# FFN weight loads held back, bias rows replicated in DRAM, and the V bias moved to O's eviction, in a transformer block on eight cores

## The diff under test

The first six FFN weight loads wait for later points. The bias rows of the projection and the FFN lie in DRAM 128 times over and are read as plain blocks. V's bias, so far a ninth matmul with one row of ones, is added by ScalarE when it evicts O, as one bias for each partition, in four operations instead of one. The last two V tiles of the second half come after wo's eight products, and the attention units of the second half start two places later. The two outer Winograd operands of x are made in one VectorE operation. All Q weights load after the last convolution piece has been issued.

```diff
-DENSE += [("k", 1, i) for i in range(8)] + [("v", 1, i) for i in range(8)]
-DENSE += [("wo", 0, i) for i in range(8)] + [("pj", 0, i) for i in range(32)]
+DENSE += [("k", 1, i) for i in range(8)] + [("v", 1, i) for i in range(6)]
+DENSE += [("wo", 0, i) for i in range(8)] + [("v", 1, 6), ("v", 1, 7)]
+DENSE += [("pj", 0, i) for i in range(32)]
 DENSE += [("wo", 1, i) for i in range(8)] + [("pj", 1, i) for i in range(32)]
 G_SLOT0 = 16
-G_WO0 = 48
+G_SLOT1 = 50
...
-S_AT = {G_SLOT0 + 3 * u if u < 8 else G_WO0 + 3 * (u - 8): u for u in range(NU)}
+S_AT = {G_SLOT0 + 3 * u if u < 8 else G_SLOT1 + 3 * (u - 8): u for u in range(NU)}
...
     def xt_ap(dc, comp):
-        return xt[:, (dc * 4 + comp) * TH:(dc * 4 + comp + 1) * TH]
+        k = dc * 4 + (0, 2, 3, 1)[comp]
+        return xt[:, k * TH:(k + 1) * TH]
+
+    def xt_outer(dc):
+        return xt[:, dc * 4 * TH:(dc * 4 + 2) * TH].rearrange(
+            "p (k j) -> p k j", k=2)
...
-                    e.matmul(bank, raw_ap(16 + dc, half)[:, t * 128:
-                                                         t * 128 + 128],
-                             wvb[:, hec * 4096 + dc * 512:
-                                 hec * 4096 + dc * 512 + 512],
-                             start=(dc == 0), stop=False)
-                e.matmul(bank, ones1[:, :],
-                         bvb[0:1, hec * 512:hec * 512 + 512],
-                         start=False, stop=True).then_inc(sem["vt_t"], 1)
+                    mm = e.matmul(bank, raw_ap(16 + dc, half)[:, t * 128:
+                                                              t * 128 + 128],
+                                  wvb[:, hec * 4096 + dc * 512:
+                                      hec * 4096 + dc * 512 + 512],
+                                  start=(dc == 0), stop=(dc == 7))
+                mm.then_inc(sem["vt_t"], 1)
...
-            dst = ot[half][:, hh * 2048:(hh + 1) * 2048].rearrange(
-                "p (c f) -> p c f", c=4)[:, :, t * 128:(t + 1) * 128]
-            src = ps_o.rearrange("p (c f) -> p c f", c=4)
-            e.activation(dst, src, AF.Copy).then_inc(sem["oev_a"], 1)
+            for j in range(4):
+                hec = 4 * hh + j
+                act = e.activation(
+                    ot[half][:, hec * TH + t * 128:hec * TH + t * 128 + 128],
+                    ps_o[:, j * 128:(j + 1) * 128], AF.Identity,
+                    bias=bvs[:, hec:hec + 1], scale=1.0)
+            act.then_inc(sem["oev_a"], 1)
...
-            d = [xsb[:, k:k + T - 1:2] for k in range(4)]
+            d1, d2 = xsb[:, 1:T:2], xsb[:, 2:T + 1:2]
+            lo = xsb[:, 0:T].rearrange("p (j k) -> p k j", k=2)
+            hi = xsb[:, 2:T + 2].rearrange("p (j k) -> p k j", k=2)
             e.wait_ge(xs_ld[dc % NXS], 16 * (dc // NXS + 1))
-            e.tensor_sub(xt_ap(dc, 0), d[0], d[2]).then_inc(sem["xt_v"], 1)
-            e.tensor_add(xt_ap(dc, 1), d[1], d[2]).then_inc(sem["xt_v"], 1)
-            e.tensor_sub(xt_ap(dc, 2), d[2], d[1]).then_inc(sem["xt_v"], 1)
-            e.tensor_sub(xt_ap(dc, 3), d[1], d[3]).then_inc(sem["xt_v"], 1)
+            e.tensor_sub(xt_outer(dc), lo, hi).then_inc(sem["xt_v"], 1)
+            e.tensor_add(xt_ap(dc, 1), d1, d2).then_inc(sem["xt_v"], 1)
+            e.tensor_sub(xt_ap(dc, 2), d2, d1).then_inc(sem["xt_v"], 1)
...
-            if p == NSLOT:
-                e.dma_start(out=bvb[:, :], in_=bv_d).then_inc(sem["bv_ld"], 16)
-            if p == NPC - 3:
-                wq_load(0)
-        for q in range(1, 4):
+        e.wait_ge(sem["piece_t"], NPC - 7)
+        for q in range(4):
             wq_load(q)
         half_load(wkb, wk, 0, "wk0_ld")
...
         for n in range(32):
             c, g = n // 4, n % 4
-            if n < NWS:
-                e.wait_ge(sem["pj_t"], 32 + 4 * (n + 3))
+            if n < 2:
+                e.wait_ge(sem["pj_t"], 56 + 4 * n)
+            elif n < NWS:
+                e.wait_ge(sem["pj_v"], 64)
             else:
                 e.wait_ge(sem["wfr_t"], n - NWS + 1)
...
             e.dma_start(out=bias_b[k % 2][:, :],
-                        in_=bcast_rows(projb_d[c:c + 1, :])
+                        in_=projb_d[c, :, :]
...
             e.dma_start(out=bias_b[c % 2][:, :],
-                        in_=bcast_rows(ffnb_d[c:c + 1, :])
+                        in_=ffnb_d[c, :, :]
```

More of the change, by code:

```diff
@@ L36 @@
 OFF_SMALL = 768
-OFF_ONES1 = 1280
+OFF_BVS = 1280
 OFF_CONVB = 1536
@@ L47 @@
 OFF_ACCQ1 = 2208
-OFF_BVB = 2560
+OFF_BIASB = 2560
 REG1 = 4608
@@ L96, in bcast_inner @@
     return dataclasses.replace(ap2d, ap=[ap2d.ap[0], ap2d.ap[1], [0, reps]])
-def bcast_rows(row):
-    return dataclasses.replace(row, ap=[[0, 128], row.ap[-1]])
 def build_nc():
@@ L122, in build_nc @@
     bo_d = dt("bo", (128, WC))
-    projb_d = dt("projb", (NCH, 512))
-    ffnb_d = dt("ffnb", (NCH, 512))
+    projb_d = dt("projb", (NCH, 128, 512))
+    ffnb_d = dt("ffnb", (NCH, 128, 512))
     probs_d = dt("probs", (128, 2))
-    bv_d = dt("bv", (1, W1))
-    ones1_d = dt("ones1", (1, 128), BF16)
+    bv_d = dt("bv", (128, WC))
     mask_d = dt("mask4", (128, 512), BF16)
@@ L139, in build_nc @@
     mask4 = sb("mask4_s", OFF_MASK4, (128, 512), BF16)
-    ones1 = sb("ones1_s", OFF_ONES1, (1, 128), BF16)
+    bvs = sb("bvs", OFF_BVS, (128, WC), F32)
     convb = sb("convb_s", OFF_CONVB, (128, QC), F32)
@@ L159, in build_nc @@
     nmr_t = sb("nmr_t", OFF_SMALL + 384, (128, 16), F32)
-    bvb = sb("bvb", OFF_BVB, (1, W1), BF16)
     bias_b = [sb("bias_a", OFF_BIASA, (128, 512), F32),
-              sb("bias_b", OFF_BVB, (128, 512), F32)]
+              sb("bias_b", OFF_BIASB, (128, 512), F32)]
     junk = sb("junk", OFF_JUNK, (128, 512), BF16)
@@ L230, in build_nc @@
     sem = {n: nc.alloc_semaphore(n) for n in (
-        "const_ld", "bv_ld", "wk0_ld", "wk1_ld", "wv0_ld", "wv1_ld",
+        "const_ld", "wk0_ld", "wk1_ld", "wv0_ld", "wv1_ld",
         "wo0_ld", "wo1_ld", "at_ld", "xn0_ld", "xn1_ld", "bi0_ld", "bi1_ld",
@@ L296, in min_piece @@
             if oc == 0:
-                e.wait_ge(sem["xt_v"], 4 * NP * (g + 1))
+                e.wait_ge(sem["xt_v"], 3 * NP * (g + 1))
             elif g == 0:
@@ L414, in tensor_prog @@
                     e.wait_ge(sem["conv_v"], 44)
-                    e.wait_ge(sem["bv_ld"], 16)
                 e.wait_ge(sem["wv0_ld" if hec == 0 else "wv1_ld"], 16)
                 for dc in range(8):
-                    e.matmul(bank, raw_ap(16 + dc, half)[:, t * 128:
-                                                         t * 128 + 128],
-                             wvb[:, hec * 4096 + dc * 512:
-                                 hec * 4096 + dc * 512 + 512],
-                             start=(dc == 0), stop=False)
-                e.matmul(bank, ones1[:, :],
-                         bvb[0:1, hec * 512:hec * 512 + 512],
-                         start=False, stop=True).then_inc(sem["vt_t"], 1)
+                    mm = e.matmul(bank, raw_ap(16 + dc, half)[:, t * 128:
[4 more added lines that the diff above has]
+                mm.then_inc(sem["vt_t"], 1)
             elif kind == "wo":
@@ L940, in sync_prog @@
             if dc >= NXS:
-                e.wait_ge(sem["xt_v"], 4 * (dc - NXS + 1))
+                e.wait_ge(sem["xt_v"], 3 * (dc - NXS + 1))
                 e.wait_ge(sem["xp_a"], dc - NXS + 1)
@@ L949, in sync_prog @@
                         (bks, bk_d), (bos, bo_d), (probs, probs_d),
-                        (ones1, ones1_d), (idb, idb_d)):
+                        (bvs, bv_d), (idb, idb_d)):
                     e.dma_start(out=sbuf_t[:, :], in_=dram_ap
@@ L1043, in stage_inputs @@
         "bo": np.ascontiguousarray(arr("attn_bo").reshape(WC, 128).T),
-        "projb": np.ascontiguousarray(arr("attn_proj_b").reshape(NCH, 512)),
-        "ffnb": np.ascontiguousarray(arr("ffn_b").reshape(NCH, 512)),
+        "projb": np.ascontiguousarray(np.broadcast_to(
+            arr("attn_proj_b").reshape(NCH, 1, 512), (NCH, 128, 512))),
+        "ffnb": np.ascontiguousarray(np.broadcast_to(
+            arr("ffn_b").reshape(NCH, 1, 512), (NCH, 128, 512))),
         "probs": np.ascontiguousarray(
             np.repeat(arr("ffn_probs"), 16).reshape(2, 128).T),
-        "bv": np.ascontiguousarray(arr("attn_bv").reshape(1, W1)),
-        "ones1": np.ones((1, 128), BF16N),
+        "bv": np.ascontiguousarray(arr("attn_bv").reshape(WC, 128).T),
         "mask4": np.ascontiguousarray(np.tile(
```

## What the kernel has to compute

```python
# x: (4, 2048, 4096); every core takes half a sequence
c = conv1d(x, conv_w, width 3, 'SAME') + conv_b        # 4096 -> 3072
q, k, v = split(c, 3)                                  # 1024 each
qh = q @ wq + bq; kh = k @ wk + bk; vh = v @ wv + bv   # 16 heads of 64
p = softmax(mask(qh / 8 @ kh.T))                       # causal, blocks of 128 tokens
o = (p @ vh) @ wo + bo
x = layernorm(x + o @ proj_w + proj_b)                 # 1024 -> 4096
y = x @ W.T + b + ((x @ A.T) * probs) @ B              # 4096 -> 4096, rank 256 in all
return layernorm(x + y)
```

## Baseline

| | |
|---|---|
| time, median of 3 | 1551.21 us (1549.88 to 1551.94) |
| profiled execution | 1548.65 us; span of the slowest core 1547.1 us |
| busy share of the span | TensorE (PE) 95%, VectorE (DVE) 49%, ScalarE (ACT) 17% |
| 740 to 830 us: TensorE busy | 90.00 of 90.00 us, granted clock 1.00 |
| 945 to 1020 us: TensorE busy | 43.15 of 75.00 us, granted clock 0.81; DMA share 0.87, 181 GB/s |
| 1020 to 1095 us: TensorE busy | 73.63 of 75.00 us; DMA share 0.18 |
| chain that ended last, 948.60 us | DMA of `bias_b` for 25.62 us |
| the same chain, 990.94 us | DMA of `bias_a` for 26.80 us |

### Profiler output for the unedited kernel

One profiled execution on the slowest core, in us unless ns is written; L12 is line 12 of the kernel. 1 busy time (PEld: TensorE's weight loads), 2 busy tenths in 40 slices (PEclk: granted clock), 3 DMA queues, 4 the chain that ended last, 5 costly groups with the idle time before them and its releaser, 6 DMA issues.

```text
span 1547.1 us, 20110 instructions; the slowest of 8 cores (1531.0 to 1547.1 us)
## 1 busy us (share of the span) xinstructions
PE 1470.6 (95%) x7216; PEld 670.2 (43%) x7216; DVE 764.0 (49%) x1321; ACT 269.0 (17%) x687; POOL 141.8 (9%) x256
## 2 busy tenths in 40 slices
PE   5989999999999999999999998669999999999996
PEld 2434444444444444444443444325444444444442
DVE  5777666666657666663343975442121221121144
ACT  2222000000000000001463644212010010010034
POOL 1011111111111111112000000000000000000000
PEclk9999999999999999999999999889999999999998
DMA  8886777777767767769964356770426337337347
GB/s 206 216 217 118 114 113 114 115 116 115 113 112 115 116 115 115 114 111 155 176 109 117 104 170 119 169 161 1 70 54 122 67 58 122 59 64 123 55 155 281
DMA packets 64675, 188.19 MB, mean 122 GB/s; under 512 B 6594, under 2 KB 6722, under 8 KB 64578
## 3 DMA queue, kind: packets, MB, share of 16 engines
q0 software_dynamic: 42448, 130.04, 51.4%
q1 hardware_dynamic: 22130, 56.85, 10.9%
HBM read 300.12 MB, written 16.78 MB: 205 GB/s over the span
## 4 chain that ended last, share of the span: by engine, by line
PE 85%; DMA 9%; DVE 3%; issue 1%; ACT 1%; SPq 1%; ACTq 0%; DVEq 0%; POOLq 0%
PE psB L313 19%; PE psA L313 18%; PE psB L481 14%; PE psA L481 14%; PE psA L440 5%; DMA xs<-xT 4%; PE psA L406 4%; PE psA L418 2%; PE psB L461 2%; DMA bias_a<-projb 2%; PE psA L430 2%; PE psB L284 2%; DMA wraw<-cw 2%; DMA bias_b<-projb 2%; PE psB L491 1%
## 5 line engine op out<-in xcount | busy, mean ns | idle before, releaser
L481 PE MATMUL psA<-wfs,x1ta 128*128 128x512 bf16 x1024 | 228.2, 379 | 0.0
L481 PE MATMUL psB<-wfs,x1tb 128*128 128x512 bf16 x1024 | 226.2, 379 | 0.0
L676 DVE TENSOR_TENSOR w<-wraw 128x512 f32<-128x512 bf16 x176 | 121.6, 691 | 190.6 <-DMA wraw<-cw 188.7
L313 PE MATMUL psA<-xt,wraw 128*128 128x512 bf16 x704 | 212.5, 379 | 1.6 <-DVE wab L680 1.6
L313 PE MATMUL psB<-xt,wraw 128*128 128x512 bf16 x704 | 211.3, 379 | 1.3 <-DVE wab L680 1.3
L313 PE MATMUL psB<-xt,wab 128*128 128x512 bf16 x704 | 209.4, 379 | 0.0
L313 PE MATMUL psA<-xt,wab 128*128 128x512 bf16 x704 | 209.4, 379 | 0.0
L891 POOL DMA_DIRECT2D wraw<-cw x192 | 101.5, 529 | 605.0 <-PE psA L313 254.4
L481 PEld LDWEIGHTS psB<-wfs,x1tb 128*128 128x128 bf16 x1024 | 100.3, 98 | 120.7
L481 PEld LDWEIGHTS psA<-wfs,x1ta 128*128 128x128 bf16 x1024 | 99.5, 98 | 117.4
L440 PE MATMUL psA<-pjw,a 128*128 128x512 bf16 x512 | 120.2, 387 | 21.0 <-DVE res L754 16.9
(11 more groups left out here) (109 smaller groups left out, 1070.4 us busy)
## 6 DMA issues: line engine op xcount, KB each, us to landing
wraw<-cw POOLq DMA_DIRECT2D x192, 384.0 KB, 4.7
wfs<-Wp POOLq DMA_DIRECT2D x32, 1024.0 KB, 9.7
xs<-xT SPq DMA_DIRECT2D x32, 513.0 KB, 19.3
xst<-xn SPq DMA_DIRECT2D x16, 1024.0 KB, 6.9
out<-stg SPq DMA_DIRECT2D x32, 512.0 KB, 4.2
pjw<-projw POOLq DMA_DIRECT2D x8, 1024.0 KB, 46.2
wqb<-wq POOLq DMA_DIRECT2D x4, 512.0 KB, 11.8
wkb<-wk POOLq DMA_DIRECT2D x2, 1024.0 KB, 24.2
```

The source lines that it names most:

```text
L313: mm = e.matmul(pbank((oc % 2) * 4 + comp), w, xt_ap(dc, comp), start=(dc == 0), stop=(dc == DC - 1))
L481: mm = e.matmul(pbank(half * 4 + t), x1t_tile(half, dc, t), wfs[n % NWS][:, i * 512:(i + 1) * 512], start=(dc == 0), stop=False)
L676: e.tensor_add(w02[:, :], raw[:, 0:n], raw[:, 2 * n:3 * n]).then_inc(sem["w02_v"], 1)
```

## Expected

Bound by TensorE where dense products and attention interleave, and by the DMA queues in the projection's second half. Terms 23.5 + 6.2 + 1 - 1, about 30 us, plus 2 to 4 for the clock: 1519 us, 1506 to 1532.

## On the chip

Faster: a run takes 2.2% less time than it did.

The changed kernel takes 1516.18 us (1512.69 to 1518.89) against 1550.55 us before in the same comparison: ratio 0.9781, interval 0.9766 to 0.9796, so 34 us or 2.2% faster.

A forecast was written before the change was run, and what follows sets the result against it.

The forecast's parts named there:

- Main cause: Second half of the projection: holding back the FFN weight tiles shortens TensorE's two waits by 22 to 25 us together.
- The clock: Second half: 2 to 4 us more gained where it keeps its clock.
- The held tiles land in time: FFN: the held-back tiles are due only after the first half's low-rank product and land in time; no size given.
- A still starts at the same point: Projection's second half: the 2 MB transfer's start is unchanged, so 6 to 9 us of a 15 to 16 us wait remain.
- the first wait: Projection's second half: TensorE's stall of 15 to 16 us, of which 7 to 9 go.
- loading Q's weights after the last convolution piece: At the convolution's end, before Q: the later load gives 1 us.
- x's operands in one operation: Stretch that waits for x's transfers: gives nothing.
- the new V order, 1 us lost net: Projection's start: two V tiles cover 3.1 us of waiting, but the later residual load may hold VectorE; 1 us lost net.
- the sixteen matmuls' 6.2: Stretch without gaps on TensorE: adding V's bias at O's eviction removes sixteen matmuls, 6.2 us.
- copying the bias rows contiguously counts nothing: Bias row loads: contiguous copies change no bytes on chip, so no gain is counted.

## Afterwards

### Why the prediction came out right, and which of its steps were wrong

The prediction was 1519 us, 1506 to 1532, faster; 1516.2 was measured. Direction, place and main cause were right. That the time came within 3 us is partly luck: gains and losses that it had not counted nearly cancelled.

**Main cause, right.** The kernel became faster because 1 MB FFN weight tiles no longer run beside the projection's residual blocks. Moving these loads alone, in the kernel before, took 1550 us to 1525.8 (ratio 0.9848); putting them back alone, in the changed kernel, cost 22 us. Forecast for this part: 22 to 25 us. The whole change shortened the second half's projection from 96.0 to 63.5 us, by the mean of the cores. How it works is in the traces: the residual block lands in 5.8 us by the median, but in up to 24.0 us on the slowest core of the kernel before and 27.2 us with the loads put back early. VectorE evicts in order, so it stands still; TensorE fills its four banks, or its two transpose buffers, and stands still too. Over 945 to 1020 us the DMA engines moved 181 GB/s before and 194 after: the stall was not bandwidth left unused, it was the order in which bytes arrived. The Trainium skill says, in DMA: Bandwidth & Descriptors (Issuing engines are not separate DMA queues), that transfers issued from different engines run on the same 16 DMA engines and interleave; the traces agree, as the residual blocks come from SyncE's queue and the tiles from GpSimd's.

**The clock, right.** The prediction counted 2 to 4 us for a second half that keeps its clock. From 945 to 1020 us the granted clock was 0.81 before and 1.00 after, and the second half's 256 projection matmuls were busy for 61.6 us before and 58.2 after: 3.4 us. It is part of what the vanished waits brought: before, the granted clock was 1.00 from 945 to 962 us, 0.59 from 962 to 977 us, where TensorE stood still, and 0.82 from 977 to 990 us, when it worked again.

**The held tiles land in time: right.** The prediction said that the tiles, asked for late, would still be there when the FFN needs them. No wait of TensorE for an FFN tile appears after, on any core. The FFN's beginning still lost 1.9 us, which had no term: the last residual block is asked for between the two late tiles, VectorE waits 7 to 11 us for it, and TensorE then waits up to 1.3 us each for normalized rows and for transposed tiles of the second half, as it did not before.

**Wrong step: "A still starts at the same point", so that 6 to 9 us of the first wait remain.** That is the wait for a transposed tile at the projection's chunk 11 (chunks are counted through both halves, so 8 to 15 are the second's). It was gone after. The transfer of A (2 MB, the FFN's low-rank matrix, on GpSimd's queue), which no line of the diff touches, started 19.6 us into the second half's projection instead of 17.6, behind the residual block of chunk 11 and not ahead of it. It now met the block of chunk 12, where TensorE waited at most 2.8 us. The mechanism was right for the old order. With the FFN loads held back in the kernel before, the wait at chunk 11 fell from 14.4 to 7.3 us by the mean of the cores. With that order brought back by loading V's bias from GpSimd's queue it was 4.7 to 9.2 us and the kernel took 1519.8 us; with chunk 11's block asked for 2.3 us later it was 7.5 to 11.0 us, and 1525.3 us. Which block A catches matters so much because the first half's 16 transposes run beside chunks 8 to 11. VectorE evicts every second one of these too, and with two buffers TensorE soon feels a wait of VectorE's (12.45 us of VectorE's cost TensorE 9.9). By chunk 12 the transposes are over, and four product banks hide some 4 us (VectorE waited 4.51 us, TensorE 0.6).

**Not counted: where V's bias is loaded.** The prediction gave 1 us for loading Q's weights after the last convolution piece. That gain is there: the wait for weight sums at the convolution's end, 1.0 to 1.3 us on four of the eight cores, is gone. Yet Q starts at 717.0 us instead of 716.1. V's bias had moved from GpSimd's queue to SyncE's, ahead of most of x's loads, and these went on 2.8 us later, in a stretch of which the prediction itself said that it waits for x. With V's bias back on GpSimd's queue Q started at 714.8 us, so by the profiles the move cost some 2 us. x's operands in one operation, forecast to give nothing, were not tried alone.

**Mis-sized: the new V order, 1 us lost net.** With the V bias at O's eviction and the old order, Q to the second wo takes 187.2 us, in the changed kernel 190.5 and before 193.2. So moving the bias is worth about 6 us, as the sixteen matmuls' 6.2 said, and the order costs 3.3. It does cover the wait for wo's eviction, but the first residual block can be asked for only when V's weights have been used for the last time, and that is now right at the projection's start. The chain after shows what waits behind it (start, length, what):

```profile
842.51 6.12 DMA bias_a<-projb
...
848.72 0.71 DVE psA L752
...
850.22 1.15 DVE negmax L721
...
851.51 0.85 ACT pexp L553 x5
...
854.67 0.94 PE psB L333 x2
```

VectorE's next maximum for the attention stands behind that eviction, the exponentials stand behind the maximum, and TensorE's next scores behind them: 4.0 us. The kernel's time alone could not show the 3.3 us (0.9772 against 0.9781, intervals overlapping).

**Probably wrong: copying the bias rows contiguously counts nothing.** The same bytes reach the chip, yet with the replicated reads put back the kernel took 1520.3 us, a ratio of 0.9817 against 0.9781, and the intervals just part. The step took equal bytes for equal time. Some 3 us of the difference lie in the two projections, where the rows are read; 2 us lie ahead of them and are not explained. Why 128 reads of one row should be slower than 128 rows was not measured by itself.

**The sum.** Forecast were 22 to 25 us for the FFN tiles, 6.2 for V's bias, nothing for the rest together, and 2 to 4 for the clock, about 32. The runs give 22 to 24 for the FFN tiles with their clock, about 6 for A's place (7.6 in the projection, less 1.6 behind it), about 3 for the bias rows, and 2.7 from Q to the second wo, less 0.9 at the start and 1.9 at the FFN's beginning: 31 to 33 of the 34 measured. These were changed one at a time or read by stage; they overlap in part and need not add exactly.

### What to carry to other kernels

Bulk loads that are due later should not run beside transfers that an in-order engine is waiting for; hold them to the last moment at which they still land. When a transfer is moved, look at the order in which issues from different queues fall, to the microsecond: here 2 us in the start of an untouched 2 MB load were worth about 6 us, and 2.3 us in the request for a block were worth 9 to 10. A constant of 4 KB that moves to another queue can cost too: look at what stands behind it there. A term that the kernel's time cannot resolve can still be read from the same stage on all cores.

### What the runs showed of the hardware

- One DMA instruction fewer on GpSimd, some 200 instructions earlier, moved the issue of a later DMA by 2.0 us on all eight cores, though its own wait was the same. The issue after it was prompt: with the FFN loads early again the first tile was asked for 26.4 us into the second half's projection (26.3 before). Putting an instruction back at the same place undid it. What in the sequencer does this is not shown. The Trainium skill, in Runtime: NRT & Kernel Launch (Instruction fetch mechanics), says that instructions are refilled in blocks of 256 and that crossing a boundary is mostly hidden; no run here shows whether such a boundary lies at this load.
- With the bias rows read 128 times from one row of DRAM, instead of as blocks of the same 256 KB, the kernel took 5 us more by the median, of which some 3 us lie where the rows are read; a single load of either lands in 6 to 8 us by the median.
- A residual block of 1 MB that lands in 5.8 us by the median took up to 27.2 us on the slowest core with 1 MB tiles on the other queue, and 12 to 21 us at the longest where only A's 2 MB or two late tiles were beside it.
- The issue of V's bias (4 KB, 128 partitions of 8 values) took SyncE 3.3 to 4.6 us in the middle of its other loads, that of the row of ones which it replaces 0.3 to 0.7 us, and GpSimd issued the same bias in 0.55 to 0.56 us among its convolution pieces. What makes the difference is not shown.
